# Another order of the bodies of six local-attention layers, with eight tiled groups of matmuls an item

## What was changed

The calls in `body` stand in another order on SyncE (DMA issues), TensorE, VectorE, ScalarE and GpSimd; some move to a neighbouring step of the pipeline (`x_4` for `x_5`, for instance). Every call is still made once for each item. In TensorE's list, `scores`, `square_sums` and `attend` stand next to each other more often: a stretch of tiled products without a whole-array product in it is a tiled group, and there are 8 in a step. In `project`, tiles 0, 5 and 10 no longer wait for `sq_done`; they still wait for `prod_done`, and VectorE's product itself waits for `sq_done`. With that TensorE has 1536 queue entries an item. The lists of SyncE, VectorE and ScalarE are reordered in the same manner as the two shown here.

```diff
@@ -736,6 +736,7 @@
 LATE = 3
 NFEW = LAYERS * (TILES + 1) + 2
 BESIDE = (0, 2, 1, 3)
+APART = (0, 5, 10)
 
 
 def layers_part(nc, X, d):
...
@@ -1001,7 +1006,8 @@
                         pe.wait_ge(wqk_loaded[g].sem, wqk_loaded[g].at(n // B, 16))
                     if 16 * n + j >= 2:
                         pe.wait_ge(prod_done.sem, 16 * n + j - 1)
-                        pe.wait_ge(sq_done.sem, 16 * n + j - 1)
+                        if j not in APART:
+                            pe.wait_ge(sq_done.sem, 16 * n + j - 1)
                     pe.matmul(pj_ps[:, j % 2, :], wqk[:, g, j % TILES, :], xs[:, n % 2, WIN:], start=True, stop=True).then_inc(proj_ready.sem, 1)
 
             def square_sums(n, g):
...
@@ -1125,65 +1131,65 @@
                     last.then_inc(res_ready, 1)
 
             def body(i, x_ahead, x_0, x_1, x_2, x_3, x_4, x_5, x_6, x_7):
+                if x_4 is not None: project(x_4, 14)
+                if x_5 is not None: scores(x_5, 2, 0); scores(x_5, 2, 1)
+                if x_7 is not None: turn_ffn_tokens(x_7)
                 if x_4 is not None: project(x_4, 15)
-                if x_5 is not None: scores(x_5, 2, 0)
-                if x_7 is not None: turn_ffn_tokens(x_7)
-                if x_5 is not None: scores(x_5, 2, 1)
                 if x_6 is not None: combine(x_6, 0, 1)
+                if x_5 is not None: token_transposes(x_5); scores(x_5, 3, 0)
                 if x_4 is not None: square_sums(x_4, 3)
-                if x_6 is not None: combine(x_6, 2)
+                if i == ITEMS + 6: turn_back(2)
+                if x_5 is not None: scores(x_5, 3, 1)
                 if x_4 is not None: sums_by_token(x_4)
-                if x_5 is not None: scores(x_5, 3, 0)
-                if i == ITEMS + 6: turn_back(2)
-                if x_6 is not None: combine(x_6, 3, 4)
-                if x_5 is not None: scores(x_5, 3, 1); token_transposes(x_5)
-                if x_6 is not None: combine(x_6, 5, 6, 7)
+                if x_6 is not None: combine(x_6, 2, 3)
                 if x_3 is not None: project(x_3, 0)
+                if x_6 is not None: combine(x_6, 4)
+                if x_3 is not None: project(x_3, 1)
+                if x_6 is not None: combine(x_6, 5, 6)
+                if x_7 is not None: spread_rstd(x_7)
+                if x_6 is not None: combine(x_6, 7)
+                if i == ITEMS + 6: turn_back(3)
+                if x_4 is not None: spread_norms(x_4, 0)
+                if x_3 is not None: project(x_3, 2)
+                if x_4 is not None: spread_norms(x_4, 1)
                 if x_6 is not None: combine(x_6, 8)
-                if x_3 is not None: project(x_3, 1)
+                if x_7 is not None: up_gate(x_7, 0)
                 if x_6 is not None: combine(x_6, 9)
-                if i == ITEMS + 6: turn_back(3)
+                if x_7 is not None: up_value(x_7, 0); up_gate(x_7, 1)
+                if x_3 is not None: project(x_3, 3)
                 if x_6 is not None: combine(x_6, 10)
-                if x_4 is not None: spread_norms(x_4, 0)
-                if x_7 is not None: spread_rstd(x_7)
-                if x_3 is not None: project(x_3, 2)
+                if x_7 is not None: up_value(x_7, 1)
+                if i == ITEMS + 6: turn_back(4)
+                if x_3 is not None: project(x_3, 4)
                 if x_6 is not None: combine(x_6, 11)
-                if x_4 is not None: spread_norms(x_4, 1)
-                if x_7 is not None: up_gate(x_7, 0)
+                if x_4 is not None: spread_norms(x_4, 2); scores(x_4, 0, 0)
+                if x_3 is not None: square_sums(x_3, 0)
+                if x_4 is not None: scores(x_4, 0, 1)
+                if x_3 is not None: project(x_3, 5)
+                if x_7 is not None: up_gate(x_7, 2)
                 if x_6 is not None: combine(x_6, 12)
-                if x_3 is not None: project(x_3, 3)
-                if x_7 is not None: up_value(x_7, 0); up_gate(x_7, 1)
-                if i == ITEMS + 6: turn_back(4)
+                if x_7 is not None: up_value(x_7, 2)
                 if x_6 is not None: combine(x_6, 13)
-                if x_7 is not None: up_value(x_7, 1)
-                if x_4 is not None: scores(x_4, 0, 0)
-                if x_3 is not None: project(x_3, 4)
-                if x_4 is not None: scores(x_4, 0, 1)
-                if x_7 is not None: up_gate(x_7, 2)
-                if x_3 is not None: square_sums(x_3, 0); project(x_3, 5)
-                if x_7 is not None: up_value(x_7, 2)
-                if x_4 is not None: scores(x_4, 1, 0)
-                if x_6 is not None: combine(x_6, 14)
                 if i == ITEMS + 6: turn_back(5)
-                if x_4 is not None: scores(x_4, 1, 1)
-                if x_3 is not None: project(x_3, 6, 7)
-                if x_6 is not None: combine(x_6, 15)
+                if x_3 is not None: project(x_3, 6)
+                if x_4 is not None: scores(x_4, 1, 0); scores(x_4, 1, 1); spread_norms(x_4, 3)
+                if x_3 is not None: project(x_3, 7)
+                if x_6 is not None: combine(x_6, 14, 15)
+                if x_3 is not None: project(x_3, 8)
                 if x_5 is not None: attend(x_5, 0)
+                if x_3 is not None: square_sums(x_3, 1)
                 if x_7 is not None: down(x_7, 0)
-                if x_3 is not None: project(x_3, 8)
-                if x_4 is not None: spread_norms(x_4, 2)
-                if x_3 is not None: square_sums(x_3, 1)
-                if x_4 is not None: spread_norms(x_4, 3)
-                if x_7 is not None: down(x_7, 1)
                 if i == ITEMS + 6: turn_back(6)
                 if x_3 is not None: project(x_3, 9)
                 if x_5 is not None: attend(x_5, 1)
-                if x_3 is not None: project(x_3, 10, 11)
+                if x_3 is not None: project(x_3, 10)
+                if x_7 is not None: down(x_7, 1)
+                if x_3 is not None: project(x_3, 11)
+                if x_5 is not None: attend(x_5, 2)
                 if x_7 is not None: down(x_7, 2)
-                if x_5 is not None: attend(x_5, 2)
-                if x_3 is not None: square_sums(x_3, 2); project(x_3, 12, 13)
+                if x_3 is not None: project(x_3, 12); square_sums(x_3, 2)
                 if x_5 is not None: attend(x_5, 3)
-                if x_3 is not None: project(x_3, 14)
+                if x_3 is not None: project(x_3, 13)
                 if i == ITEMS + 5: turn_back(0, 1)
 
             bodies(body)
...
@@ -1516,21 +1519,22 @@
                                    ALU.mult).then_inc(p_ready.sem, 1)
 
             def body(i, x_ahead, x_0, x_1, x_2, x_3, x_4, x_5, x_6, x_7):
-                if x_7 is not None: normal_probs(x_7, 0)
+                if x_7 is not None: normal_probs(x_7, 1)
                 if x_6 is not None: rotate(x_6, 2, 1); add_squares(x_6, 6, 7)
-                if x_7 is not None: normal_probs(x_7, 1); less_max(x_7, 2); scale_scores(x_7, 2)
-                if x_6 is not None: rotate(x_6, 3, 0)
-                if x_7 is not None: less_max(x_7, 3); normal_probs(x_7, 2); scale_scores(x_7, 3)
-                if x_6 is not None: rotate(x_6, 3, 1)
+                if x_7 is not None: less_max(x_7, 2); scale_scores(x_7, 2)
+                if x_6 is not None: rotate(x_6, 3, 0); rotate(x_6, 3, 1)
                 if x_5 is not None: add_squares(x_5, 0)
-                if x_7 is not None: normal_probs(x_7, 3)
-                if x_5 is not None: add_squares(x_5, 1); rotate(x_5, 0, 0); rotate(x_5, 0, 1)
+                if x_7 is not None: less_max(x_7, 3); scale_scores(x_7, 3)
+                if x_5 is not None: rotate(x_5, 0, 0); add_squares(x_5, 1)
+                if x_7 is not None: normal_probs(x_7, 2); normal_probs(x_7, 3)
+                if x_5 is not None: rotate(x_5, 0, 1); add_squares(x_5, 2)
                 if x_6 is not None: less_max(x_6, 0); scale_scores(x_6, 0)
-                if x_5 is not None: add_squares(x_5, 2, 3); rotate(x_5, 1, 0); rotate(x_5, 1, 1)
+                if x_5 is not None: rotate(x_5, 1, 0); add_squares(x_5, 3)
                 if x_6 is not None: less_max(x_6, 1)
-                if x_5 is not None: add_squares(x_5, 4)
+                if x_5 is not None: rotate(x_5, 1, 1); add_squares(x_5, 4)
                 if x_6 is not None: scale_scores(x_6, 1)
                 if x_5 is not None: add_squares(x_5, 5); rotate(x_5, 2, 0)
+                if x_6 is not None: normal_probs(x_6, 0)
 
             bodies(body)
```

More of the change, by code:

```diff
@@ L953, in body @@
             def body(i, x_ahead, x_0, x_1, x_2, x_3, x_4, x_5, x_6, x_7):
[L954 to L964, removed]
-                if x_7 is not None: next_w2(x_7)
+                if x_3 is not None: next_wqk(x_3, 1)
+                if x_4 is not None: keys(x_4, 3)
+                if x_3 is not None: next_wqk(x_3, 2); queries(x_3, 2); queries(x_3, 3)
+                if x_5 is not None: next_mvo(x_5, 1)
```

(88 more changed lines are left out.)

## What the kernel has to compute

```python
def attn_layer(x, Wqkv, qs, ksc, Wo):            # 16 heads of 64, windows of 32 tokens
    q, k, v = heads(split(x @ Wqkv, 3))
    q = l2norm(q) * qs
    k = l2norm(k) * ksc
    q, k = rotary(q), rotary(k)                  # scaled tables for q, inverse ones for k
    sim = q @ k.T * 8, a window against itself and the one before, masked
    return softmax(sim) @ v, heads joined, @ Wo

def ffn_layer(x, g, bln, W1, b1, W2, b2):
    a, gate = split((layernorm(x) * g + bln) @ W1 + b1, 2)
    return a * gelu(gate) @ W2 + b2

for i in range(6):
    x = attn_layer(shift_tokens(x), ...) + x
    x = ffn_layer(shift_tokens(x), ...) + x
```

## Where the time went without the edit

| | |
|---|---|
| time, median of 3 runs | 3386.54 us (3386.09 to 3388.63) |
| profiled execution | 3384.84 us, its span 3383.0 us |
| TensorE matmul busy | 3228.3 us, 95% |
| TensorE weight load busy | 1496.3 us, 44% |
| VectorE busy | 2841.0 us, 84% |
| ScalarE busy | 1766.0 us, 52% |
| GpSimd busy | 2647.8 us, 78% |

### One profiled run, no edit

The page is one execution under the profiler, slowest core; times in us unless marked ns, Lnnn a source line. Parts: engine busy times, 40 slices in busy tenths (PEclk is TensorE's granted clock), DMA queues, the critical chain, the costliest instruction groups (busy, mean ns, idle before and its releaser), DMA issues.

```text
span 3383.0 us, 96906 instructions
## 1 busy us (share of the span) xinstructions
PE 3228.3 (95%) x39772; PEld 1496.3 (44%) x39772; DVE 2841.0 (84%) x3719; ACT 1766.0 (52%) x2636; POOL 2647.8 (78%) x1918
## 2 busy tenths in 40 slices
PE   6899976899999999999999999999999999999988
PEld 4333232444444444444444444444444444444443
DVE  6899936888888888888888888888888888888863
ACT  2578853455555555545555555555555555555542
POOL 3223217999899999999999989989989999888961
PEclk7899997999999999999999999999999999999999
DMA  7333122333333333333333333333333333333321
GB/s 215 83 62 65 39 95 70 84 79 80 86 84 92 85 79 78 94 77 92 84 80 86 84 90 86 80 81 89 81 90 85 80 86 82 90 84 79 79 64 53
DMA packets 200487, 283.38 MB, mean 84 GB/s; under 512 B 56561, under 2 KB 82417, under 8 KB 199153
## 3 DMA queue, kind: packets, MB, share of 16 engines
q1 hardware_dynamic: 196304, 262.75, 31.6%
q10 hardware_dynamic: 3744, 14.43, 1.2%
HBM read 44.30 MB, written 19.55 MB: 19 GB/s over the span
## 4 chain that ended last, share of the span: by engine, by line
PE 78%; SPq 2%; POOL 2%; DVE 1%; issue 1%; DMA 1%; ACT 1%; DVEq 0%; POOLq 0%
PE ly_pj_ps L1005 20%; PE ly_to_ps L1081 20%; PE ly_pair_ps L1069 11%; PE ly_pair_ps L1049 9%; PE ly_to_ps L1111 4%; PE ly_pair_ps L1099 4%; PE ly_pair_ps L1103 3%; PE ly_nq_ps L1015 3%; PE ly_pair_ps L1036 2%; SPq L914 1%; PE ly_pair_ps L1089 1%; PE ly_pair_ps L1058 1%; SPq L904 1%; PE ly_pair_ps L1029 1%; DMA ly_kp<-ly_kr 0%
## 5 line engine op out<-in xcount | busy, mean ns | idle before, releaser
L1206 DVE SCALAR_TENSOR_TENSOR ly_prod<-ly_pj_ps,ly_few,ly_tables 128x1024 f32<-128x1024 f32 x768 | 964.9, 1272 | 149.4 <-ACT ly_sq L1403 132.2
L1005 PE MATMUL ly_pj_ps<-ly_xs,ly_wqk 128*128 128x512 f32 x1536 | 802.0, 625 | 30.6 <-DVE ly_prod L1206 14.8
L1081 PE MATMUL ly_to_ps<-ly_u,ly_mvo 128*128 128x512 f32 x1536 | 763.8, 606 | 0.9 <-issue 0.7
L1403 ACT ACTIVATE ly_sq<-ly_pj_ps 128x512 f32<-128x512 f32 x768 | 451.4, 603 | 574.7 <-PE ly_pj_ps L1005 494.1
L1499 POOL TENSOR_TENSOR ly_sq<-ly_sq 128x512 f32<-128x512 f32 x384 | 488.1, 1278 | 119.1 <-ACT ly_sq L1403 118.2
L1503 POOL TENSOR_TENSOR ly_sx<-ly_sx,ly_smax 128x1024 f32<-128x1024 f32 x192 | 365.7, 1905 | 126.0 <-DVE ly_smax L1282 125.5
L1434 ACT COPY ly_u<-ly_pair_ps 128x1024 f32<-128x1024 f32 x384 | 369.4, 1013 | 133.0 <-PE ly_pair_ps L1069 133.0
L1005 PEld LDWEIGHTS ly_pj_ps<-ly_xs,ly_wqk 128*128 128x128 f32 x1536 | 266.8, 192 | 347.7 <-issue 236.9
L1049 PEld LDWEIGHTS ly_pair_ps<-ly_kp,ly_qp 64*32 64x32 f32 x24576 | 277.4, 106 | 281.3 <-issue 242.6
L1081 PEld LDWEIGHTS ly_to_ps<-ly_u,ly_mvo 128*128 128x128 f32 x1536 | 272.6, 190 | 276.2 <-issue 262.9
L1069 PE MATMUL ly_pair_ps<-ly_pt,ly_xt 32*128 32x512 f32 x3072 | 385.3, 615 | 9.5 <-ACT ly_u L1434 6.8
(11 more groups left out here) (125 smaller groups left out, 4232.4 us busy)
## 6 DMA issues: line engine op xcount, KB each, us to landing
ly_qp<-ly_qr SPq DMA_DIRECT2D x1536, 64.0 KB
ly_kp<-ly_kr SPq DMA_DIRECT2D x1536, 64.0 KB, 2.0
ly_xt<-ly_xt SPq DMA_DIRECT2D x48, 192.0 KB
ga_parts_dram<-ga_parts SPq DMA_DIRECT2D x16, 384.0 KB, 2.4
ga_qs<-ga_parts_dram SPq DMA_DIRECT2D x96, 64.0 KB
ga_ks<-ga_parts_dram SPq DMA_DIRECT2D x96, 64.0 KB
ly_wqk<-in_wqk SPq DMA_DIRECT2D x24, 256.0 KB, 3.8
ly_mvo<-mvo_dram SPq DMA_DIRECT2D x24, 256.0 KB, 3.8
```

The costliest lines, as they stand in the source:

```text
L1005: pe.matmul(pj_ps[:, j % 2, :], wqk[:, g, j % TILES, :], xs[:, n % 2, WIN:], start=True, stop=True).then_inc(proj_ready.sem, 1)
L1081: last = pe.matmul(to_ps[:], mvo[:, 4 * (h // 4) + BESIDE[h % 4], :], u[:, :, :, h, :].rearrange("p t c q -> p (t c) q"), start=(h == 0), ...
L1206: dve.scalar_tensor_tensor(prod[:, k], pj_ps[:, j % 2, :].unsqueeze(1).to_broadcast([P, 2, N]), gains[:, n // B, k:k + 1], tables[:, table ...
L1403: act.activation(sq[:, k, :], pj_ps[:, j % 2, :], ACT.Square).then_inc(sq_done.sem, 1)
```

## Timing with the edit

Run time went down by 2.4%.

The kernel after takes 3303.77 us (median of 4 runs, 3300.86 to 3305.34) against 3386.32 us before in the same comparison: 82.5 us less, a ratio of 0.9756 with a 95% interval of 0.974 to 0.9773. The prediction was 3322 us with a range of 3306 to 3362 us.

The account below looks back on a forecast made before the run. TensorE, busy 576.58 of 576.70 us over ten items, was taken to set the pace. From 3386.5 us, 68 were subtracted for fewer tiled stretches and joined score pairs and 4 added for new waits: 3322 us, range 3306 to 3362.

Parts of the forecast that it names:

- The main cause: TensorE's list: 15 stretches of tiled products become 8, 0.19 us for each stretch taken out, 1.33 us an item.
- The score pairs: TensorE's list: two pairs of score groups now back to back may save up to 0.1 us each.
- the 64 to 72 us that were summed: Steady part: stretches taken out and score pairs together save 1.33 to 1.5 us an item, over 48 items.
- The step that failed: Three waits left out, on a semaphore that a wait on the products already covers: given nothing.
- The second step: New waits between engines, mostly in the lead-in and lead-out, give back a few microseconds, 4 us in the sum.
- The slower side: GpSimd's wait for score maxima doubles, its item takes 60.0 us, the kernel 3497 us; chance of slower 0.10.

## Review

### Why the prediction was right in direction and 18 us short

**The main cause, forecast and shown.** TensorE set the pace, and each change between products on parts of the array and products on the whole array cost it some 0.1 us. The new order has 8 stretches of tiled products an item instead of 15. The whole-array products fell from 37.66 to 36.34 us an item, 1.32 us or 63 us in all; the prediction had 1.33, from 0.19 us for a pair of borders. With seven of the joined places split again and everything else new the kernel took 3377.9 us instead of 3303.8, and with three of them 3336.1. Some 13 us of either difference are a new wait for a copy of the norms, 0.28 us an item. Without it the whole-array products grew in both by 0.10 us for each edge at which one stands next to a tiled product. So the order of TensorE's list is the cause of some 60 to 74 of the 82.5 us.

**The score pairs.** The prediction allowed up to 0.1 us for each of two pairs of score halves that stand back to back. A pair saves 0.17 us (1.41 us against twice 0.79), so the two save 0.33. On average the scores fell by only 0.17 us an item, since some groups took longer than these lengths, and more so in the new order. Borders and pairs together, a steady period went from 57.74 to 56.24 us, which over 48 items is 72 us, at the upper end of the 64 to 72 us that were summed.

**The step that failed: the three waits.** They were given nothing, because another wait already covers what they wait for. As waits they do cost nothing, and in the old order leaving them out alone gave 3381.6 us, no measurable difference. But they lengthen TensorE's instruction list: 1539 entries an item with them, 1537 without. The list is fetched 256 entries at a time, so with 1539 the places where a fetched block ends move by three entries with each item, and with 1537 by one. In the new order, with its dense score groups, TensorE then runs out of instructions when a block ends inside one: with the waits put back the new kernel took 3313.6 us, 10 to 13 us more than the kernel after, and from 800 to 3200 us TensorE was idle for 22.1 us instead of 11.8. The kernel after missed the range of 3306 to 3362 us by 2 us, and with the waits kept it would have been inside. The mechanism shows in a sharper case. The old kernel with TensorE's 15 groups joined to 9 took 3430.2 us with the three waits and 3363.5 us without. In the first of the two, 34 of the 35 pauses of over 0.4 us came at one place of TensorE's entries counted modulo 256, and ended 1.2 to 1.6 us after a packet of instructions. That a block comes too late because the scores use one up in 1.4 us is inferred; no run changed the rate of the fetch.

**The second step: new waits, and where.** The prediction added 4 us of new waits, mostly in the lead-in and lead-out. With the three waits put back the new order did have 4.6 us more idle time on TensorE than the old one. But it lay elsewhere: 10.1 us more in between, and 5.5 us less in the first 800 and the last 150 us. In the kernel after, idle time fell by 8.0 us in all: by 6.5 us at the two ends (118.7 to 115.9 us and 25.6 to 22.0 us) and by 1.4 us between them (10.3 to 8.9 us). With the 71.5 us of shorter busy time, where the prediction had 68, this closes the 79.5 us by which the profiled span fell. Nearly all of the 18 us that the forecast was off are in these two terms: 12 us of idle time and 3.5 us of busy time. The remaining 3 us are the difference between the two profiled executions and the medians. What in the order shortened the ends was not tried.

**The slower side.** The fear was that GpSimd's wait for the score maxima, 42.2 us in 1000, would double. It fell to 7.4 us, and that saved nothing: TensorE was busy throughout in both kernels. The prediction's sum for this case also took GpSimd's 5.2 idle us an item as fixed, where they are slack that a longer wait of its own uses up first. But TensorE does come to wait for other engines when only its own list is changed. The old kernel with TensorE's groups joined and the three waits out took 3363.5 us, in part as it waited for copies of the norms and tokens. The reordered lists of the other engines give little time by themselves: with them and 15 groups the kernel took 3377.9 us, with the old ones, 15 groups and the three waits out 3381.6. That they are what lets TensorE keep its gain is likely and not shown by itself.

### What to carry to other kernels

Where TensorE is busy throughout, count the changes between tiled and whole-array products in its list and price one from two timeline rows: the start-to-start time of the same product with and without a tiled neighbour. Then check that the other engines' lists still deliver in time, since a joined list asks for their results in another order. In an unrolled loop count the queue entries of an iteration as well: the "issue" waits inside a group that waits for nothing, and periods that drift in length though the code is the same, are signs that a block of the instruction fetch has come to end in a dense stretch. The test is to count the entries between two halts: here they were whole multiples of 256, within one or two.

### What the runs showed of the hardware that was not expected

- Three redundant waits, two entries of 1539 in an item's list, were worth 66.7 us of 3430 in one order, about 10 us in another, and nothing measurable in a third. The Trainium skill ("Runtime: NRT & Kernel Launch", Instruction fetch mechanics) tells that the queue is refilled in 16 KiB blocks of 256 instructions; the trace agrees, with 60 packets and 0.98 MB in ten items of 1537 entries. The same section holds the fetch to be hidden because instructions are issued more slowly than it fills; here it was not always, with a halt of 1.75 us inside one group of score matmuls that has no wait, and 54.6 us of such halts in the slowest kernel.
- Such a halt can cost more than itself. Behind the one of 1.75 us four whole-array matmuls took 2.57 us from start to start, 1.72 us elsewhere. The granted clock had been 1.00, the 2.4 GHz level, before the halt, and over the next stretch the trace shows a mean of 0.63 of it, so that most of the stretch ran at the 1.2 GHz level (start and end, length, then TensorE's busy time and, third from the end, its granted clock):

```profile
1978.43:1981.85 3.42, 3.42 (x9) 1.80 (x9) 3.07 (x7) 0.00 (x0) 2.67 (x3) 0.63 0.00 0
1971.52:1974.77 3.25, 3.25 (x25) 1.34 (x23) 3.25 (x11) 0.00 (x0) 2.67 (x3) 1.00 0.33 81
```
